# Graph layers on 8 cores: W1 loaded in two transfers, its low part shared by two engines, orders laid anew

### What does this kernel compute?

```python
def hypergraph_conv(x, adj, W, b):
    H = (adj != 0)
    Dn = 1 / einsum('nce,ne->nc', H, adj[:, 0, :])
    Be = 1 / H.sum(axis=1)
    m = Be[:, :, None] * einsum('nce,nch->neh', H, einsum('ncd,hd->nch', x, W))
    return Dn[:, :, None] * einsum('nce,neh->nch', H, m) + b
# layer 1: h = layer_norm(relu(hypergraph_conv(x, adj, W1, b1)), gamma, beta)
#          x = norm(x + hypergraph_conv(h, adj, W2, b2) + x)
# layer 2: three times adj @ (x @ W) + b, relu between
# layer 3: relu([x, adj @ x / deg] @ W.T)
# layer 4: attention exp(leaky(8 tanh((s_i + s_j) / 8))) * adj, rows normed, @ x @ w
```

### What does the change do?

W1 comes in two transfers, `W1a` (its first half of the contraction) and `W1b` (the second half with the parameter columns). ScalarE copies each half in a step of its own (`W1h0`, `W1h1`), GpSimd subtracts the low part of the first half (`W1l0`) and VectorE that of the second (`W1l1`). `U1a` multiplies the first half after waiting for it, then the second. The loads up to W1 stand in the old order, those after it in another, and the orders of all engines are laid anew: among other things `X1l/2`, `X2l/2` and `Al/0` move from VectorE to GpSimd, `X1l/3` and `X2l/3` from GpSimd to VectorE, and `X2l/0` from GpSimd to VectorE.

```diff
 ORDER_SP = """
-    adj/2 adj/0 x/0 adj/3 adj/1 W1 x/2 b1 W2 x/1 C2 C1 x/3 vectors h_away/0 WT h_home/0 C3 h_away/1 h_away/2
+    adj/2 adj/0 x/0 adj/3 adj/1 W1a W1b b1 x/2 W2 x/1 C1 x/3 vectors C2 h_away/0 WT h_home/0 w h_away/1 h_away/2
...
 ORDER_PE = """
-    Ka/2 K/2 Ka/0 K/0 ones Ka/3 K/3 Z/0 Ka/1 K/1 U1a/0 U1/0 U0/0 sums hT0/0 Z/2 sumsT Z/1 U1a/2 U1/2 U0/2 U1a/1 U1/1
+    Ka/2 K/2 Ka/0 K/0 ones Ka/3 K/3 Z/0 Ka/1 K/1 U1a/0 U1/0 U0/0 sums hT0/0 Z/2 Z/1 sumsT U1a/2 U1/2 U1a/1 U0/2 U1/1
...
 ORDER_SC = """
-    BHl/2 xh/0 BHl/0 Kh/2 Kh/0 BHl/3 aTh/1 W1h BHl/1 Zh/0 aTh/0 Kh/1 xh/2 h1/0 xh/1 aTh/3 h0/0 hTh0/0 Zh/2 Zh/1 xh/3
+    BHl/2 xh/0 BHl/0 Kh/2 Kh/0 BHl/3 W1h0 aTh/1 W1h1 BHl/1 Zh/0 aTh/0 xh/2 Kh/1 h1/0 xh/1 h0/0 hTh0/0 Zh/2 aTh/3
...
 ORDER_DV = """
-    HT/2 Be/2 BHh/2 HT/0 Be/0 BHh/0 HT/3 Be/3 BHh/3 dmax/0 drec/0 dmax/2 Dn/0 Kl/0 HT/1 Be/1 drec/2 BHh/1 W1l Zl/0
+    HT/2 Be/2 BHh/2 HT/0 Be/0 BHh/0 HT/3 Be/3 BHh/3 dmax/0 drec/0 dmax/2 Dn/0 Kl/0 HT/1 Be/1 BHh/1 W1l1 drec/2 Dn/2
...
 ORDER_GP = """
-    Bel/2 w_colh/2 w_coll/2 Bel/0 w_colh/0 w_coll/0 xl/0 Bel/3 w_colh/3 w_coll/3 Bel/1 w_colh/1 w_coll/1 aTl/1 xl/2
+    Bel/2 w_colh/2 w_coll/2 Bel/0 w_colh/0 w_coll/0 Bel/3 w_colh/3 w_coll/3 xl/0 Bel/1 w_colh/1 w_coll/1 W1l0 xl/2
...
-                "W1": load("W1", W1_and_columns[:, :], W1_columns), "b1": load("b1", b1_t[:, :], b1_rows),
+                "W1a": load("W1a", W1_and_columns[:, 0:FH], W1_columns[:, 0:FH]),
+                "W1b": load("W1b", W1_and_columns[:, FH:], W1_columns[:, FH:]), "b1": load("b1", b1_t[:, :], b1_rows),
...
             def u_first(q):
-                weights_split("W1")
+                weights_split("W1a")
                 pe.wait_ge(*after("Zh", q))
-                product([(1, ps[q][:, 1, :], True, True)], op[q], W1p, T, FH, passes=LEFT_HIGH,
+                product([(1, ps[q][:, 1, :], True, True)], op[q], W1p, [0], FH, passes=LEFT_HIGH, stop=False)
+                weights_split("W1b")
+                product([(1, ps[q][:, 1, :], True, True)], op[q], W1p, [1], FH, passes=LEFT_HIGH, start=False,
                         stop=False).then_inc(pe_done[q], 1)
...
-                "W1h": weight_high("W1", W1p[0][:, :, :], raw_W1), "C1h": weight_high("C1", Cp[0][0][:, :, :], raw_C[0]),
+                "W1h0": weight_high("W1a", W1p[0][:, 0, :], raw_W1[:, 0, :]),
+                "W1h1": weight_high("W1b", W1p[0][:, 1, :], raw_W1[:, 1, :]), "C1h": weight_high("C1", Cp[0][0][:, :, :], raw_C[0]),
...
-            def w1_low():
-
-                dve.wait_ge(high_set["W1"], 1)
-                nc.vector.tensor_tensor(W1p[1][:, :, :], raw_W1, f32(W1p[0][:, :, :]), ALU.subtract)\
-                    .then_inc(low_set["W1"], 1)
+            def w1_low(k, name):
+
+                def step():
+                    dve.wait_ge(high_set[name], 1)
+                    nc.vector.tensor_tensor(W1p[1][:, k, :], raw_W1[:, k, :], f32(W1p[0][:, k, :]), ALU.subtract)\
+                        .then_inc(low_set[name], 1)
+                return step
...
+                "W1l0": weight_low("W1a", W1p[1][:, 0, :], raw_W1[:, 0, :], W1p[0][:, 0, :]), "aTl": adj_low, ...
```

More of the change, by code:

```diff
@@ L46 @@
 ORDER_SP = """
-    adj/2 adj/0 x/0 adj/3 adj/1 W1 x/2 b1 W2 x/1 C2 C1 x/3 vectors h_away/0 WT h_home/0 C3 h_away/1 h_away/2
-    h_home/1 h_home/2 w h_away/3 h_home/3 store0/2 store0/0 store1/2 store1/0 store0/1 store1/1 store1/3 store0/3
+    adj/2 adj/0 x/0 adj/3 adj/1 W1a W1b b1 x/2 W2 x/1 C1 x/3 vectors C2 h_away/0 WT h_home/0 w h_away/1 h_away/2
+    h_home/1 C3 h_home/2 h_away/3 h_home/3 store1/2 store1/0 store0/0 store0/2 store0/1 store1/1 store1/3 store0/3
 """
 ORDER_PE = """
-    Ka/2 K/2 Ka/0 K/0 ones Ka/3 K/3 Z/0 Ka/1 K/1 U1a/0 U1/0 U0/0 sums hT0/0 Z/2 sumsT Z/1 U1a/2 U1/2 U0/2 U1a/1 U1/1
[L52 to L56, removed]
+    Ka/2 K/2 Ka/0 K/0 ones Ka/3 K/3 Z/0 Ka/1 K/1 U1a/0 U1/0 U0/0 sums hT0/0 Z/2 Z/1 sumsT U1a/2 U1/2 U1a/1 U0/2 U1/1
+    U0/1 Pa/0 Z/3 hT0/1 Pm/0 Pb/0 hT0/2 U1a/3 U1/3 U0/3 ya/0 y/0 Pa/1 Pm/1 Pb/1 Pa/2 Pm/2 Pb/2 hT0/3 ya/1 Z1a/0 Z1/0
+    ya/2 y/2 X1a/0 X1/0 Pa/3 y/1 S2a/0 S2/0 Pm/3 Pb/3 Z1a/2 X2a/0 Z1/2 X2/0 ya/3 y/3 X1a/2 X1/2 vT S3a/0 S3/0 Z1a/1
+    Z1/1 S2a/2 S2/2 o3a/0 o3/0 X1a/1 X1/1 X2a/2 X2/2 Z1a/3 Z1/3 S2a/1 S2/1 S3a/2 S3/2 X1a/3 X1/3 X2a/1 X2/1 o3a/2
+    o3/2 GTa/0 x2t/0 GT/0 S3a/1 S3/1 S2a/3 S2/3 o3a/1 o3/1 X2a/3 X2/3 P1/0 agga/0 agg/0 S3a/3 S3/3 GTa/2 x2t/2 GT/2
+    o3a/3 s_row/0 o3/3 GTa/1 x2t/1 GT/1 P1/2 agga/2 agg/2 P1/1 GTa/3 x2t/3 GT/3 agga/1 s_row/2 agg/1 Ra/0 R/0 P1/3
     agga/3 agg/3 s_row/1 Ra/2 R/2 Oa/0 O1/0 O0/0 Oa/2 s_row/3 O1/2 O0/2 Ra/1 R0/1 R1/1 Oa0/1 Oa1/1 O1/1 O0/1 Ra/3
@@ L66 @@
-    GTh/2 x3/0 tanh/0 leaky/0 x2Th/1 GTh/1 exp/0 x2/3 x2h/3 x2s/3 Ah/0 eps3/3 x2Th/3 GTh/3 x3/2 tanh/2 leaky/2 exp/2
-    Rh/0 Ah/2 x3/1 tanh/1 leaky/1 exp/1 Rh/2 Ah/1 x3/3 tanh/3 leaky/3 Rh0/1 Rh1/1 exp/3 Ah/3 out0/0 out1/0 Rh0/3
-    Rh1/3 out0/2 out1/2 eps4_1/3 out0/1 eps4_0/3 out1/1
+    BHl/2 xh/0 BHl/0 Kh/2 Kh/0 BHl/3 W1h0 aTh/1 W1h1 BHl/1 Zh/0 aTh/0 xh/2 Kh/1 h1/0 xh/1 h0/0 hTh0/0 Zh/2 aTh/3
+    xh/3 Zh/1 Kh/3 W2h C2h C1h h1/1 aTh/2 h1/2 hTh1/0 Zh/3 hTh0/1 h0/1 h0/2 hTh0/2 Vh/0 WTh hTh1/1 hTh1/2 h1/3 x1/0
@@ new lines @@
+    Vh/1 x1h/0 h0/3 Vh/2 hTh0/3 Z1h/0 C3h X1f/0 X1h/0 hTh1/3 x1/2 x1h/2 S2h/0 Vh/3 Z1h/2 X2f/0 X2h/0 x1/1 x1h/1
+    X1f/2 X1h/2 S3h/0 Z1h/1 x1/3 x1h/3 S2h/2 X1f/1 X1h/1 X2f/2 X2h/2 wh Z1h/3 S2h/1 x2/0 S3h/2 x2h/0 X1f/3 X1h/3
+    x2s/0 X2f/1 X2h/1 eps3/0 x2Th/0 GTh/0 S3h/1 S2h/3 x2/2 x2h/2 x2s/2 eps3/2 X2f/3 X2h/3 x2/1 x2h/1 x2s/1 S3h/3
+    x2Th/2 GTh/2 x3/0 tanh/0 eps3/1 x2Th/1 GTh/1 leaky/0 exp/0 x2/3 x2h/3 x2s/3 Ah/0 eps3/3 x2Th/3 GTh/3 x3/2 tanh/2
+    leaky/2 exp/2 Rh/0 Ah/2 x3/1 tanh/1 leaky/1 exp/1 Rh/2 Ah/1 x3/3 tanh/3 leaky/3 Rh0/1 Rh1/1 exp/3 Ah/3 out0/0
@@ L69 @@
+    out1/0 Rh0/3 Rh1/3 out0/2 out1/2 eps4_1/3 out0/1 eps4_0/3 out1/1
 """
 ORDER_DV = """
-    HT/2 Be/2 BHh/2 HT/0 Be/0 BHh/0 HT/3 Be/3 BHh/3 dmax/0 drec/0 dmax/2 Dn/0 Kl/0 HT/1 Be/1 drec/2 BHh/1 W1l Zl/0
-    gh Dn/2 Kl/2 dmax/1 Upre1/0 Upre0/0 hB1/0 drec/1 Dn/1 wcol Kl/1 bnh/0 hTl0/0 Zl/2 aggrh/0 centre dmax/3 b2half
-    Zl/1 drec/3 Upre1/2 Dn/3 Kl/3 Upre1/1 W2l Upre0/1 hB1/1 Upre0/2 hB1/2 bb Zl/3 V/0 bnh/1 hTl0/1 bnh/2 hTl0/2 t1/0
-    aggrh/1 bn1/0 aggr1/0 Upre1/3 V/1 aggrh/2 Upre0/3 hB1/3 V/2 wsub bnh/3 hTl0/3 Z1l/0 t1/2 bn1/2 aggrh/3 aggr1/2
@@ L75 @@
[L75 to L79, removed]
@@ L80 @@
-    bn4_1/2 bn4_0/2 qinv/1 aggr4/2 q/1 Al/3 t4_1/1 t4_0/1 bn4_1/1 Rl0/3 Rl1/3 bn4_0/1 qinv1/3 aggr4/1 t4_1/3 bn4_1/3
-    aggr4_1/3 qinv0/3 t4_0/3 bn4_0/3 aggr4_0/3 out1/3 out0/3
+    HT/2 Be/2 BHh/2 HT/0 Be/0 BHh/0 HT/3 Be/3 BHh/3 dmax/0 drec/0 dmax/2 Dn/0 Kl/0 HT/1 Be/1 BHh/1 W1l1 drec/2 Dn/2
+    Zl/0 Kl/2 gh Upre1/0 dmax/1 Upre0/0 hB1/0 wcol drec/1 Dn/1 Kl/1 bnh/0 hTl0/0 Zl/2 centre aggrh/0 dmax/3 Zl/1
+    Upre1/2 drec/3 W2l Upre1/1 b2half Dn/3 Kl/3 Upre0/1 hB1/1 bb Upre0/2 hB1/2 Zl/3 V/0 bnh/1 hTl0/1 bnh/2 hTl0/2
@@ new lines @@
+    t1/0 aggrh/1 bn1/0 aggr1/0 Upre1/3 Upre0/3 aggrh/2 V/1 hB1/3 V/2 bnh/3 hTl0/3 Z1l/0 wsub t1/2 aggrh/3 bn1/2
+    aggr1/2 X1l/0 t1/1 bn1/1 aggr1/1 V/3 S2l/0 va Z1l/2 X2l/0 t1/3 bn1/3 aggr1/3 S3l/0 vrow Z1l/1 degc/0 S2l/2 t2/0
+    bn2/0 aggr2/0 vsum X1l/1 vc Z1l/3 S2l/1 S3l/2 X1l/3 degc/2 t2/2 bn2/2 X2l/1 aggr2/2 rdeg/2 GTl/0 x2Tl/0 S3l/1
+    S2l/3 degc/1 t2/1 bn2/1 aggr2/1 X2l/3 rdeg/0 t3/0 bn3/0 aggr3/0 sv/0 S3l/3 GTl/2 x2Tl/2 degc/3 t2/3 bn2/3
+    aggr2/3 rdeg/1 GTl/1 x2Tl/1 A/0 t3/2 bn3/2 sv/2 aggr3/2 GTl/3 x2Tl/3 rdeg/3 t3/1 bn3/1 aggr3/1 A/2 sv/1 Rl/0
@@ L82 @@
+    t3/3 bn3/3 aggr3/3 sv/3 A/1 Rl/2 qinv/0 q/0 t4_1/0 t4_0/0 qinv/2 bn4_1/0 q/2 bn4_0/0 t4_1/2 t4_0/2 aggr4/0 Rl0/1
+    Rl1/1 A/3 bn4_1/2 bn4_0/2 qinv/1 aggr4/2 q/1 Al/3 t4_1/1 t4_0/1 bn4_1/1 Rl0/3 Rl1/3 bn4_0/1 qinv1/3 aggr4/1
+    t4_1/3 bn4_1/3 aggr4_1/3 qinv0/3 t4_0/3 bn4_0/3 aggr4_0/3 out1/3 out0/3
 """
 ORDER_GP = """
-    Bel/2 w_colh/2 w_coll/2 Bel/0 w_colh/0 w_coll/0 xl/0 Bel/3 w_colh/3 w_coll/3 Bel/1 w_colh/1 w_coll/1 aTl/1 xl/2
-    xl/1 aTl/3 aTl/0 xb/0 xl/3 hTl1/0 rsh/0 xb/1 aTl/2 C3l Vl/0 C1l hTl1/1 rsh/1 rs1/0 nb1/0 hTl1/2 rsh/2 x1l/0 Vl/2
@@ new lines @@
+    aTl/1 xl/1 aTl/3 xl/3 C2l aTl/0 xb/0 hTl1/0 rsh/0 aTl/2 C1l Vl/0 xb/1 hTl1/1 rsh/1 rs1/0 nb1/0 hTl1/2 rsh/2
+    x1l/0 Vl/2 xb/2 Vl/1 x1b/0 rs1/2 nb1/2 hTl1/3 rsh/3 x1l/2 rs1/1 nb1/1 Vl/3 C3l xb/3 x1l/1 X1l/2 rs1/3 nb1/3 WTl
+    x1l/3 rs2/0 nb2/0 X2l/2 x1b/1 x2l/0 x1b/2 rs2/2 wl nb2/2 x1b/3 rs2/1 nb2/1 x2l/2 rs3/0 nb3/0 s8/0 x2l/1 x3h/0
+    x3l/0 rs2/3 nb2/3 x2l/3 rs3/2 nb3/2 s8/2 Al/0 x3h/2 x3l/2 rs3/1 nb3/1 s8/1 Al/2 x3h/1 x3l/1 rs3/3 nb3/3 s8/3
+    Al/1 x3h/3 x3l/3 rs4/0 nb4/0 rs4/2 nb4/2 rs4/1 nb4/1 rs4_1/3 rs4_0/3
@@ L173, in graph_layers @@
         sum_column_set = sem("sum_column_set")
-        loaded = {name: sem(f"{name}_in") for name in ("W1", "b1", "vectors", "W2", "C1", "C2", "C3", "WT", "w")}
-        high_set = {name: sem(f"{name}_high_set") for name in ("W1", "W2", "C1", "C2", "C3", "WT", "w")}
```

(21 more changed lines are left out.)

### What did one profiled run look like?

How to read it: one execution, slowest core, us unless ns; L and a number is a source line. 1 busy time by engine, 2 the same in 40 slices (tenths; PEclk the granted TensorE clock), 3 DMA queues, 4 the chain that set the end, 5 groups by cost and what they waited for, 6 DMA issues and landing times.

```text
span 126.4 us, 2590 instructions; the slowest of 8 cores (124.6 to 126.4 us)
## 1 busy us (share of the span) xinstructions
PE 116.6 (92%) x888; PEld 112.3 (89%) x888; DVE 97.7 (77%) x277; ACT 88.5 (70%) x175; POOL 85.2 (67%) x141
## 2 busy tenths in 40 slices
PE   6938999999999999999999999999999999998820
PEld 6928989889989999999999999999999999996710
DVE  0847988999899998698584845863878869899981
ACT  4248965588365862959657997679798798997740
POOL 5143859175988969999975973439945558797360
PEclk9999999998899999999999999999999999999997
DMA  4789953840435022000000000000000000000044
GB/s 105 197 289 298 332 196 93 184 140 3 169 85 163 3 83 83 8 0 0 0 5 0 3 0 0 5 0 0 0 0 5 0 0 0 0 8 0 0 166 169
DMA packets 6301, 8.82 MB, mean 70 GB/s; under 512 B 528, under 2 KB 3600, under 8 KB 6288
## 3 DMA queue, kind: packets, MB, share of 16 engines
q1 hardware_dynamic: 6288, 8.66, 22.4%
HBM read 6.56 MB, written 2.10 MB: 68 GB/s over the span
## 4 chain that ended last, share of the span: by engine, by line
PE 85%; DMA 5%; ACT 3%; issue 1%; POOL 1%; SPq 1%; DVE 1%; POOLq 1%
PE ps L331 62%; PE ps L457 9%; DMA cur<-in_x_dram 5%; PE ps L547 5%; PE ps L556 4%; PE ps L468 1%; PE ps L523 1%; PE ps L365 1%; ACT big_low L709 1%; PE ps L622 1%; SPq L277 1%; ACT op_high L795 1%; POOLq L108 1%; POOL small L1315 1%; ACT rows_high L678 0%
## 5 line engine op out<-in xcount | busy, mean ns | idle before, releaser
L1231 POOL TENSOR_TENSOR rows_low<-cur,rows_high 128x512 fp32r<-128x512 f32 x16 | 19.1, 1193 | 9.1 <-ACT rows_high L684 5.6
L984 DVE TENSOR_TENSOR op_low<-ps,op_high 128x512 fp32r<-128x512 f32 x18 | 12.3, 685 | 6.2 <-ACT op_high L722 6.0
L722 ACT ACTIVATE op_high<-ps 128x512 fp32r<-128x512 f32 x18 | 10.7, 593 | 5.3 <-PE ps L331 5.2
L1315 POOL TENSOR_TENSOR small<-small,minus_half 128x2 f32<-128x2 f32 x19 | 13.2, 693 | 0.4 <-DVE small L1022 0.4
L1231 POOL TENSOR_TENSOR op_low<-hid,op_high 128x512 fp32r<-128x512 f32 x7 | 9.2, 1311 | 5.3 <-ACT op_high L691 5.3
L665 ACT ACTIVATE cur<-tmp,small 128x256 f32<-128x256 f32 x16 | 8.8, 596 | 0.7 <-POOL small L1323 0.6
L1314 POOL TENSOR_TENSOR small<-small,minus_one 128x2 f32<-128x2 f32 x15 | 2.9, 195 | 7.4 <-DVE small L1022 3.9
L1299 POOL TENSOR_TENSOR tmp<-cur,vectors 128x512 f32<-128x512 f32 x4 | 5.4, 1348 | 3.5 <-DVE vectors L856 3.5
L765 ACT ACTIVATE hid<-hid 128x512 f32<-128x512 f32 x8 | 5.0, 629 | 3.8 <-DVE hid L993 2.3
L756 ACT ACTIVATE ps<-ps,raw_W 128x256 f32<-128x256 f32 x10 | 4.1, 444 | 4.7 <-PE ps L331 4.7
L939 DVE TENSOR_SCALAR_CACHE_REDUCE op_high<-adj 128x256 fp32r<-128x256 f32 x8 | 3.0, 414 | 5.4 <-DMA adj<-in_adjT_dram 5.4
(11 more groups left out here) (206 smaller groups left out, 442.9 us busy)
## 6 DMA issues: line engine op xcount, KB each, us to landing
adj<-in_adjT_dram SPq DMA_DIRECT2D x4, 256.0 KB, 4.8
cur<-in_x_dram SPq DMA_DIRECT2D x4, 256.0 KB, 8.9
h_blocks<-raw_W SPq DMA_DIRECT2D x4, 256.0 KB, 2.3
raw_W<-h_blocks SPq DMA_DIRECT2D x4, 256.0 KB, 3.8
out_dram<-hid SPq DMA_DIRECT2D x8, 128.0 KB, 1.9
raw_C<-in_C_dram SPq DMA_DIRECT2D x3, 256.0 KB, 9.5
raw_W<-in_W_columns_dram SPq DMA_DIRECT2D x1, 518.0 KB, 7.9
raw_W<-in_W2T_dram SPq DMA_DIRECT2D x1, 512.0 KB, 9.9
```

The costliest lines, as they stand in the source:

```text
L722: nc.scalar.activation(op[q][0][:, :, :], bank[q][0], ACT.Copy).then_inc(sc_done[q], 1)
L984: nc.vector.tensor_tensor(op[q][1][:, :, :], bank[q][0], f32(op[q][0][:, :, :]), ALU.subtract).then_inc(dv_done[q], 1)
L1231: return nc.gpsimd.tensor_tensor(dst, whole, f32(high), ALU.subtract)
L1315: nc.gpsimd.tensor_tensor(col(q, RS), mv(q)[:, :, 1], minus_half[:, :], ALU.pow)\
```

### How long did it take before?

| | |
|---|---|
| time, median of 3 runs (lowest to highest) | 127.21 us (126.67 to 127.31) |
| the profiled execution's own time | 128.19 us |
| its span, slowest core (all cores) | 126.4 us (124.6 to 126.4) |
| TensorE busy, share of the span | 116.6 us (92%) |
| VectorE | 97.7 us (77%) |
| ScalarE | 88.5 us (70%) |
| GpSimd | 85.2 us (67%) |
| DMA, hardware queue, share of 16 engines | 22.4% |

### What was predicted before the run?

TensorE was taken to bound the kernel where the change acts and long after. The sum was 127.2 us plus about 0.3 us of wait for GpSimd's half of W1, other terms nothing: 127.5 us, range 126.7 to 128.5.

### Did it help?

The kernel now needs 1.4% more time.

The changed kernel took 128.87 us (median of 4 runs, 128.0 to 129.55), the kernel before 126.94 us on the same chip (4 runs, 126.37 to 127.31): a ratio of 1.0135, with a 95% interval of 1.0092 to 1.0179. The change makes the kernel slower by 1.9 us. Executions in which a die or some of its cores ran markedly longer at a lower granted clock are left out of every median and ratio in this document.

What follows compares the result with a forecast made beforehand.

Steps and rivals of the forecast that it cites:

- the new orders: All engines' lists: can only add small waits; GpSimd's slower subtractions priced at 0 to 0.8 us, nothing likeliest.
- TensorE never waits between about 12 and 110 us: From 11.8 to about 110.8 us TensorE never waits, so any stall put there goes into the end in full.
- the wait for GpSimd's half of W1: At the first product with W1: GpSimd's half ends between 15.0 and 15.55 us; TensorE waits 0 to 0.55, about 0.3.
- a cost of the split away from W1: Beyond W1's first product: TensorE's amount of work unchanged; ScalarE's smaller pieces and the earlier transfer save nothing; no cost added.
- The way to a faster kernel, by the clock: Between 20 and 40 us: clock 0.95 lost about 1.0 us; full speed would give 126.4 us; faster by over 0.5%: 0.2.

### Why was the prediction wrong?

The forecast was 127.5 us (126.7 to 128.5), with a time within 0.5% of the kernel before as the likeliest case. The kernel took 128.87 us against 126.94, 1.35% more [0.92%, 1.79%], and a second time 1.56% more [1.11%, 2.01%].

**The cause.** Two losses of about equal size add up, both on TensorE's way to the end: a stall at the first product with W1, and new orders of steps that hold TensorE up elsewhere. With the old orders and only W1 split and shared, the kernel lost 0.66% [0.36%, 0.96%]; with the new orders and W1 undivided it lost 0.74% [0.40%, 1.07%]. On a typical core TensorE's way, from the end of the product ahead of the first one with W1 to the end of its last product, grew by 1.3 to 1.5 us in the changed kernel: 0.61 us at that first product and 0.7 to 0.9 after it. The first was gone when both low halves were put on VectorE (the way then grew by 0.87 us), and about two thirds of what the new orders lose on a typical core were gone when two places of them were put back.

**Right: TensorE never waits between about 12 and 110 us, so a stall put there reaches the end in full.** With the old orders and only W1 split and shared, none of the stall was made up in the 5 us behind it (4.92 us, 4.93 before), and the way to the end grew by it. In the whole change the way grew by the stall too, less about 0.16 us that the new orders lose there without it.

**Too low: the wait for GpSimd's half of W1, between 0 and 0.55 us, "about 0.3".** On most cores the upper bound was the value. GpSimd's half took 1.74 us where the same shape undisturbed took 1.19 to 1.30, since it stood still for most of what VectorE's half had left; TensorE waited 0.52 us on seven of eight cores in one profile of the change and on six in the other. With TensorE's usual overlap of 0.09 us between two products lost too, the term was 0.61 on a typical core. The row that the sum used already showed it: a subtraction on GpSimd beside VectorE's of 1.23 us took 2.28, longer by about what VectorE had left. Halving that gave 0.55; taking the middle between 0.55 and nothing supposed that the two might miss each other, though before the change VectorE began at 13.67 us and GpSimd came free at 13.8. They did meet, and what varied was who began first. Where GpSimd did, on one of eight cores in the second profile of the change and on three with only W1 split and shared, its half took 1.27 to 1.29 us, VectorE's took 1.27 to 1.74 where it takes 0.69, and TensorE's first product with W1 did not wait. With both halves on VectorE instead, the gap was gone.

**Missed: a cost of the split away from W1, which the sum put at nothing.** In every kernel with W1 in two transfers, one relu of ScalarE out of PSUM, of lane 0, starts 0.40 us after the end of its product instead of 0.10, on all eight cores, and TensorE then starts the next product that needs it 0.24 us late. That is most of the 0.29 us that the kernel with only W1 split and shared loses behind the first 5 us. Timeline of core 2 after, TensorE and ScalarE:

```profile
48.14 0.64 PE L332 MATMUL ps<-op_low,C_high 128*128 128x256 f32 x4
...
49.18 0.81 ACT L759 ACTIVATE ps<-ps,raw_W 128x256 f32<-128x256 f32 x2 [2.11 <-PE ps L332]
```

And the new orders with W1 undivided, core 4:

```profile
48.52 0.64 PE L331 MATMUL ps<-op_low,C_high 128*128 128x256 f32 x4
...
49.26 0.81 ACT L756 ACTIVATE ps<-ps,raw_W 128x256 f32<-128x256 f32 x2 [1.81 <-PE ps L331]
```

The product ends at 48.78 in the first and at 49.16 in the second. What holds ScalarE for 0.30 us is not shown. Its wait for the product is over 0.34 us before the relu starts, where it is 0.05 otherwise, so it isn't the product that comes late. The kernels with two transfers also have one more copy on ScalarE ahead of the relu, and no run separates the two; that the extra instruction counts, and not the transfers, is possible and was not tried.

**The step that failed: the new orders, priced at 0 to 0.8 us "with nothing as the likeliest".** They cost 0.9 us in time alone. The reason given was that GpSimd takes over some subtractions at about twice VectorE's time; by the waits of its profiles, none of those holds TensorE up for more than 0.03 us. What it had out of sight were places where a list itself makes TensorE wait, and with five lists laid anew there were several. About 0.6 us of it on a typical core are two places. One is a 256 KB load put between two transfers of h, which comes home later: lane 2's way home took 3.6 and 3.8 us in two profiles of the changed kernel, 4.0 with the new orders alone and 3.3 with the load back in its old place (medians over the cores), and TensorE waited up to 0.45 us for it, on three of eight cores in either profile of the changed kernel and on five with the new orders alone. The other is a division put ahead of a norm's work on VectorE, which then idled 0.29 us for TensorE while that work lay at hand, and held TensorE up by 0.2 us on every core. The load is worth about 0.4 us and the division about 0.2 by the stretches of TensorE's way that hold them. With these two put back, the typical core's loss to the orders fell from 0.75 to 0.15 us; the time itself, set by the slowest core, went from 0.74% [0.40%, 1.07%] to 0.61% [0.31%, 0.91%], which doesn't tell the two kernels apart. About 0.3 us of the orders' loss on TensorE's way stays unexplained.

**The way to a faster kernel, by the clock, was none.** The forecast held that a full clock between 20 and 40 us would give 126.4 us (127.5 less its 1.0 is 126.5). The 0.95 granted between 20 and 40 us was real and cost that execution 0.7 us on the cores of one die and, at 0.88 or 0.89, 1.8 on those of the other, by their way against a second profile of the kernel before; and the second showed 1.00 on all cores. The dip was an event of one execution, so its removal could not be a gain. Comparing the first two profiles alone hid the loss: one way was slow by the clock, the other by waits, and they came out alike.

**Still open.** The change cost 1.9 to 2.1 us of time but 1.5 on a typical core. The rest lies in the slowest core of each run, which was 1.4 us behind the typical one in the second timing of the change and 0.8 in the kernel before. In each profile the first x lands between 1.7 and 3.8 us apart among the cores, and no run showed whether the change makes that worse or these few runs had more of it. A low granted clock is no more frequent: over all runs counted, 2 of 80 cores of the changed kernel had a mean below 0.98, and 7 of 280 of the kernel before.

### What carries over to other kernels?

Where the bounding engine never waits, price each reordering by what it could hold up, and not at nothing: a new order can only lose there what it doesn't gain at the ends, and here it lost 0.9 us. A subtraction shared by GpSimd and VectorE gained little while both read their operands from SBUF: the one that began second stood still, so the two halves took 1.85 us from the first start to the last end where one after the other they would take about 1.98 (0.69 and 1.29). Ask which of the two begins first, and which half the bounding engine needs first. Take a second profile of the kernel before you read a difference of a microsecond off one pair.

### What did the runs show of the hardware?

A late start cost more than its delay. On core 1 after, TensorE idled 2.43 us for its operand near 8 to 10 us, and near the end of that idle time the granted clock fell to 0.50, the lower of its two levels of 1.2 and 2.4 GHz. Windows of that core (after the engines' busy times: granted clock, DMA share, GB/s):

```profile
9.00:10.00 1.00, 0.04 (x1) 0.05 (x1) 0.81 (x5) 1.00 (x4) 0.00 (x0) 0.82 1.02 327
10.00:11.00 1.00, 1.00 (x5) 1.00 (x6) 0.84 (x4) 0.39 (x1) 0.65 (x4) 0.50 1.14 329
...
13.00:14.00 1.00, 1.00 (x10) 1.00 (x10) 0.93 (x8) 1.00 (x3) 0.00 (x0) 0.97 1.11 363
```

The first products of TensorE after the idle time, in its timeline:

```profile
9.96 1.23 PE L332 MATMUL ps<-big_low,op_high 128*128 128x258 f32 x4 [2.43 <-ACT big_low L712]
10.98 1.48 PE L417 MATMUL ps<-ones 128*128 128x128 f32 x6
```

The same groups took 0.75 and 0.83 us on core 1 before, where TensorE had idled 1.85 us and the clock did not fall; the fall cost about 1 us on that core. A fall also came with idle times of 2.07 us (the second profile of the change), 1.82 us (only W1 split and shared) and 1.61 us (the new orders alone), so no length of idle time alone tells it here.

When VectorE and GpSimd subtract at once, either can be the one that stands still. GpSimd's 128x512 took 1.74 us in place of 1.19 to 1.30 where VectorE had begun first, and VectorE's took 1.70 in place of 0.69 where GpSimd had begun 0.14 us ahead of it. Another surprise is the 0.30 us by which one relu of ScalarE starts late whenever W1 comes in two transfers, told above.
